# A six-block decoder on one core: order of ScalarE and GpSimd work, rope operands and shift transfers changed

## The edit

Four things are changed.

1. ScalarE: `kT` (or `raw` of k in the rope block) is copied before the second exponential, not after it; the logits and `q_bf` follow that exponential.
2. GpSimd: in a step that sends rows, the send (`dest` and two indirect transfers) comes first, then the bias add, then `k_masked`, then the norm's small operations; before, the norm came first and the send last. The copies into `kept` leave GpSimd: SyncE transfers them. The add of `h_all` to `x_all` (128 elements per step on GpSimd) is done by four operations of 1,024 elements on VectorE in the experts' step 2.
3. Rope: VectorE multiplies q by the cosines and sines straight from `in_bank`; ScalarE's copy of q into `raw` is gone. TensorE, before it overwrites `in_bank`, waits for these two readers and not for `q_bf` and `q_rows`.
4. `shift` has the half inside the head, so one transfer writes both halves: four transfers per sequence in blocks 2 and 3 (five in block 0), six before.

```diff
@@ TensorE, attention
+                    if a is not None and STAGES[an]["rope"] and not (isinstance(a, int) and a == 0):
+                        after(pe, rawk_done, a)
+                        after(pe, qprod_done, a)
+                    elif a is not None or u is not None or z is not None:
@@ ScalarE, attention
-                    if k is not None:
-                        exponential(kg, kp, 1)
...
                         if STAGES[an]["rope"]:
-                            act.activation(raw[:, ap, 2:4, :],
+                            act.activation(raw[:, ap, :, :],
                                            in_bank[:, K_COLS.start:KSW_COLS.stop].rearrange("p (j s) -> p j s", s=S),
                                            ACT.Copy).then_inc(rawk_done, 1)
-                            after(act, qprod_done, a - 1)
-                            act.activation(raw[:, ap, 0:2, :],
-                                           in_bank[:, Q_COLS.start:QSW_COLS.stop].rearrange("p (j s) -> p j s", s=S),
-                                           ACT.Copy).then_inc(rawq_done, 1)
                         else:
                             act.activation(kT[:, a4, :], in_bank[:, K_COLS], ACT.Identity,
                                            bias=col(COL_BK + an)).then_inc(k_done, 1)
...
+                    if k is not None:
+                        exponential(kg, kp, 1)
+                    if u is not None:
+                        logits(u, ug, par, o, layer_of.get(on))
+                    if a is not None and not STAGES[an]["rope"]:
+                        after(act, rowmax_ps, 2 * ag - 2)
+                        act.activation(q_bf[:, ap, :], in_bank[:, Q_COLS], ACT.Identity, ...)
@@ VectorE, attention
-                        after(dve, rawq_done, a + 1)
+                        after(dve, q_ps, ag + 1)
+                        after(dve, rawk_done, a + 1)
-                        dve.tensor_tensor(prod[:, ap, 0:2, :], raw[:, ap, 0:2, :], rope[:], ALU.mult) \
+                        dve.tensor_tensor(prod[:, ap, 0:2, :],
+                                          in_bank[:, Q_COLS.start:QSW_COLS.stop].rearrange("p (j s) -> p j s", s=S),
+                                          rope[:], ALU.mult) \
                             .then_inc(qprod_done, 1)
@@ VectorE, experts
                     if isinstance(t, int) and t == 2:
                         weights_of_choices(l)
+                        if l == 0:
+                            dve.wait_ge(resid_done, 3 * B)
+                            for c in range(4):
+                                of = slice(8 * c, 8 * c + 8)
+                                dve.tensor_tensor(x_all[:, of, :], x_all[:, of, :], h_all[:, of, :], ALU.add).then_inc(x_kept, 1)
@@ GpSimd, attention
+                    if w is not None:
+                        send()
+                    elif e is not None or r is not None:
+                        normalise()
+                    ... (the bias add, then kT of rope, then k_masked)
+                    if w is not None and (e is not None or r is not None):
+                        normalise()
-                        pool.tensor_copy(kept[:, w, 0:CHOICE.start], r_row[:, (par - SEND) % 4, 0:CHOICE.start])
-                        pool.tensor_copy(kept[:, w, CHOICE], topi[:, wp, 0:2]).then_inc(r_kept, 1)
@@ SyncE, attention
+                            low, high = shift[63:128:64, cp, :, 0, quad], shift[63:128:64, cp, :, 1, quad]
+                            if quad.start < 64:
+                                sp.dma_start(low, row).then_inc(shift_in[cp], 16)
+                            elif cn == 0 and quad.stop == S:
+                                ... (two transfers)
+                            else:
+                                sp.dma_start(shift[63:128:64, cp, :, :, quad], row.unsqueeze(1).to_broadcast([H, 2, 32])) \
+                                    .then_inc(shift_in[cp], 16)
+                    if v is not None:
+                        apart(sp, (r_sum_done, vg + 1))
+                        sp.dma_start(kept[:, v, 0:CHOICE.start], r_row[:, (par - SEND) % 4, 0:CHOICE.start]).then_inc(r_kept[(par - SEND) % 4], 16)
```

More of the change, by code:

```diff
@@ L79 @@
 ROWS_OUT = TRASH + SLOTS * 512
-TILED, DIFFS, ROUTED = (2, 38), (4, 39), (21, 42)
+TILED, DIFFS, ROUTED = (2, 39), (5, 40), (22, 43)
 N_ZERO = 2 * B
-N_KEPT = 28
-LOGITS, TOP, CHOICE, PLACES = slice(0, 16), slice(16, 24), slice(26, 28), slice(24, 26)
+N_KEPT = 30
+LOGITS, TOP, CHOICE, PLACES, TOPI = slice(0, 16), slice(16, 24), slice(28, 30), slice(24, 26), slice(26, 34)
 PACK1, PACK2 = F + FCH, F + 128
@@ L134, in build @@
         ctxT = sb("ctxT", [128, 2, S])
-        raw = sb("raw", [128, 2, 4, S])
+        raw = sb("raw", [128, 2, 2, S])
         prod = sb("prod", [128, 2, 4, S])
@@ L149, in build @@
         negmaxT = sb("negmaxT", [128, 2, 32], BF16)
-        shift = sb("shift", [128, 2, 2, H // 2, S], BF16)
+        shift = sb("shift", [128, 2, H // 2, 2, S], BF16)
         shift_row = sb("shift_row", [128, 2, PER, S], BF16)
@@ L175, in build @@
         r_xT = sb("r_xT", [128, 2, S])
-        r_row = sb("r_row", [128, 4, N_KEPT])
-        topi = sb("topi", [128, 2, 8], U32)
+        r_row = sb("r_row", [128, 4, 34])
         onehot = sb("onehot", [128, 2, 2, 16], BF16)
@@ L216, in build @@
         scattered = [sem(f"scattered{p}") for p in range(2)]
+        r_kept = [sem(f"r_kept{p}") for p in range(4)]
         gathered = [[sem(f"gathered{l}_{p}") for p in range((2, 4)[l])] for l in range(2)]
@@ L307, in shift_landed @@
             if n in MASKED:
-                return shift_in[p], (b // 2 + (B // 2 * MASKED[n] + 1)) * 96 + 16 * (n >= 2)
+                return shift_in[p], (b // 2 + (B // 2 * MASKED[n] + 1)) * (80 if n == 0 else 64) + 16 * (16 + 1) * (n >= 2)
             return shift_row_in[p], (b // 2 + (B // 2 * ROWED[n] + 1)) * 64
@@ L315, in shift_read @@
             semaphore, count = shift_landed(n, b, p)
-            return semaphore, count - (96 if n in MASKED else 64)
+            return semaphore, count - (80 if n == 0 else 64)
         def start(eng):
@@ L366, in body @@
                     mn, m_, mg, mp = sequence(segment, n_, t, par, MIX)
+                    vn, v, vg, vp = router_item(segment, n_, t, par, SEND)
                     if mn == 3 and m_ is not None:
@@ L378, in body @@
                         if cn == 1 and isinstance(c, int) and c < 2:
-                            sp.dma_start(shift[:, cp, 0, :, 64:128],
+                            sp.dma_start(shift[:, cp, :, 0, 64:128],
                                          zeros_bf[:].unsqueeze(1).to_broadcast([128, H // 2, 64])) \
@@ L386, in body @@
                                 continue
[L387 to L391, removed]
+                            low, high = shift[63:128:64, cp, :, 0, quad], shift[63:128:64, cp, :, 1, quad]
+                            if quad.start < 64:
+                                sp.dma_start(low, row).then_inc(shift_in[cp], 16)
+                            elif cn == 0 and quad.stop == S:
+                                sp.dma_start(low[:, :, 0:31], row[:, 0:31]).then_inc(shift_in[cp], 16)
+                                sp.dma_start(high, row).then_inc(shift_in[cp], 16)
+                            else:
[4 more added lines that the diff above has]
+                        sp.dma_start(kept[:, v, 0:CHOICE.start], r_row[:, (par - SEND) % 4, 0:CHOICE.start]).then_inc(r_kept[(par - SEND) % 4], 16)
                     if e is not None and STAGES[n]["mask"] == "keys":
@@ L537, in key_scores @@
                                 to = score[64 * half:64 * half + 64, 2 * pair + a, :].rearrange("p (h q) -> p h q", q=S)
-                                src = shift[rows, p, half, PER * pair:PER * pair + PER, :]
+                                src = shift[rows, p, PER * pair:PER * pair + PER, half, :]
                                 if st["mask"] == "window" and half == 0:
@@ L740, in exponential, with logits @@
                                    ACT.Exp, scale=SCALE).then_inc(exp_done, 1)
-                def logits(ug, par):
+                def logits(u, ug, par, o, ol):
                     after(act, r_logit_ps, ug + 1)
-                    after(act, r_kept, ug - 3)
-                    act.activation(r_row[:, (par - ROUTER) % 4, LOGITS], in_bank[:, LOGIT_COLS], ACT.Copy) \
-                        .then_inc(r_logit_done, 1)
+                    after(act, r_dest_done, ug - 3)
+                    if o is not None:
+                        act.wait_ge(r_kept[(par - ROUTER) % 4], (o // 4 + (8 * ol + 1)) * 16)
+                    act.activation(r_row[:, (par - ROUTER) % 4, LOGITS], in_bank[:, LOGIT_COLS], ACT.Copy).then_inc(r_logit_done, 1)
                 def body(n_, t, par):
@@ L820, in body @@
                                            bias=col(COL_BK + an)).then_inc(k_done, 1)
[L821 to L827, removed]
+                    if k is not None:
```

(63 more changed lines are left out.)

16 lines of the change are left out of this document (7 added, 9 removed).

## The program it belongs to

```python
x = x + _L0_attn_ref(_layernorm(x), ...)        # causal window of 64
x = x + _L0_xattn_ref(_layernorm(x), ctx, ...)  # cross attention, no mask
x = x + _L0_ffn_ref(_layernorm(x), ...)         # inner causal attention, then top-2 routing over 16 experts
x = x + _L1_attn_ref(_layernorm(x), ...)        # causal, rotary embedding on q and k
x = x + _L1_xattn_ref(_layernorm(x), ctx, ...)  # cross attention with a key mask
x = x + _L1_ffn_ref(_layernorm(x), ...)         # top-2 routing over 8 experts
```

## The kernel as it stood

| what | number |
|---|---|
| profiled execution, its own time | 1564.57 us |
| its span in the profile | 1562.7 us |
| busy in the span: PE, DVE, ACT, POOL | 1285.6, 963.1, 845.0, 787.1 us |
| PE and POOL busy in 50 to 225 us (block 0) | 170.43 and 73.10 of 175 us |
| PE and POOL busy in 235 to 410 us (block 1) | 153.53 and 78.30 of 175 us |
| PE and POOL busy in 440 to 640 us (block 2) | 175.82 and 152.76 of 200 us |
| PE and DVE busy in 690 to 790 us (experts of block 2) | 100.00 and 27.16 of 100 us |
| PE and DVE busy in 830 to 1020 us (block 3) | 157.86 and 144.78 of 190 us |
| PE and POOL busy in 1060 to 1250 us (block 4) | 170.87 and 127.00 of 190 us |

### Profiler output for the unedited kernel

One profiled execution on the slowest core, in us unless ns is written; L12 is line 12 of the kernel. 1 busy time (PEld: TensorE's weight loads), 2 busy tenths in 40 slices (PEclk: granted clock), 3 DMA queues, 4 the chain that ended last, 5 costly groups with the idle time before them and its releaser, 6 DMA issues.

```text
span 1562.7 us, 45963 instructions
## 1 busy us (share of the span) xinstructions
PE 1285.6 (82%) x13571; PEld 789.4 (51%) x13572; DVE 963.1 (62%) x2536; ACT 845.0 (54%) x1934; POOL 787.1 (50%) x1438
## 2 busy tenths in 40 slices
PE   3999998888998888369967888889988883999950
PEld 1455555555555554247744444445555552577740
DVE  3677777777788888332216777777888884111114
ACT  1566667666776776244414555555776762544410
POOL 2444444444457777715544444334477776254540
PEclk9899999999999999679987999999999995899985
DMA  4111114444211111146620000000011110555534
GB/s 136 44 43 48 42 58 114 109 109 109 70 30 40 35 41 36 35 134 187 192 68 12 19 17 18 18 17 9 15 34 32 28 28 30 140 155 150 145 97 136
DMA packets 109603, 108.66 MB, mean 70 GB/s; under 512 B 29940, under 2 KB 87156, under 8 KB 109236
## 3 DMA queue, kind: packets, MB, share of 16 engines
q1 hardware_dynamic: 100404, 88.60, 20.7%
q0 software_dynamic: 9088, 18.70, 3.3%
HBM read 55.53 MB, written 50.60 MB: 68 GB/s over the span
## 4 chain that ended last, share of the span: by engine, by line
PE 50%; issue 16%; POOL 11%; DVE 9%; ACT 5%; DMA 3%; SPq 2%; POOLq 1%; DVEq 1%; ACTq 0%
PE out_bank L489 16%; PE score L489 15%; PE in_bank L489 8%; PE rowmax L489 6%; DVE negmax L920 4%; POOL expert_in L1345 4%; POOL k_masked L1317 2%; ACT probs L738 2%; POOL rstd L1290 2%; PE in_bank L587 2%; DVE prod L1014 1%; PE rowmax L705 1%; PE out_bank L647 1%; PE in_bank L593 1%; DMA moved<-expert_out 1%
## 5 line engine op out<-in xcount | busy, mean ns | idle before, releaser
L920 DVE TENSOR_REDUCE negmax<-rowmax 128x8 bf16<-128x1024 f32 x320 | 391.4, 1223 | 99.2 <-PE rowmax L489 96.4
L738 ACT ACTIVATE probs<-score 128x1024 f32<-128x1024 f32 x320 | 327.9, 1025 | 86.3 <-PE score L489 85.8
L1257 POOL DMA_INDIRECT expert_out<-rows_out,out_row x156 | 150.6, 966 | 185.8 <-issue 128.2
L1317 POOL TENSOR_TENSOR k_masked<-kT,quad_head 128x512 bf16<-128x512 f32 x160 | 166.3, 1039 | 125.3 <-ACT kT L819 120.7
L872 ACT ACTIVATE hidden<-score,pack 128x512 f32<-128x512 f32 x156 | 106.4, 687 | 149.7 <-PE score L489 148.9
L489 PE MATMUL rowmax<-k_masked,q_bf 32*128 32x512 bf16 x640 | 126.5, 389 | 72.2 <-POOL k_masked L1317 39.5
L489 PE MATMUL out_bank<-probs,v_pair 128*32 128x128 f32 x5120 | 174.8, 277 | 6.1 <-issue 2.9
L489 PE MATMUL score<-q_rows,kT 32*128 32x512 f32 x1280 | 178.0, 625 | 0.0
L1280 POOL TENSOR_SCALAR vareps<-moments 128x1 f32<-128x1 f32 (+1 forms) x174 | 40.1, 230 | 258.0 <-DVE moments L989 239.3
L1345 POOL DMA_INDIRECT expert_in<-r_x,dest x128 | 132.4, 1035 | 55.9 <-issue 55.0
L489 PEld LDWEIGHTS out_bank<-probs,v_pair 128*32 128x32 f32 x5120 | 133.4, 110 | 34.1 <-issue 22.0
(11 more groups left out here) (171 smaller groups left out, 2432.6 us busy)
## 6 DMA issues: line engine op xcount, KB each, us to landing
expert_in<-hidden SPq DMA_DIRECT2D x32, 524.1 KB
tile_rows<-expert_in SPq DMA_DIRECT2D x55, 258.0 KB, 3.7
pack<-in_pack SPq DMA_DIRECT2D x39, 320.0 KB
pack<-in_pack SPq DMA_DIRECT2D x39, 258.0 KB, 3.1
shift<-negmaxT SPq DMA_DIRECT2D x544, 1.0 KB
expert_in<-hidden SPq DMA_DIRECT2D x32, 258.0 KB
moved<-expert_out SPq DMA_DIRECT2D x64, 128.0 KB, 2.0
ctxT<-in_ctx SPq DMA_DIRECT2D x64, 64.0 KB, 2.7
```

Source lines behind the costliest of these rows:

```text
L738: act.activation(probs[:, kp, 2 * PER * pair:2 * PER * pair + 2 * PER, :].rearrange("p h q -> p (h q)"), score[:, 2 * pair:2 * pair + 2, : ...
L920: dve.tensor_reduce(of_pair, rowmax[:].rearrange("p b (h k) -> p b h k", k=S), X_AXIS, ALU.max, negate=True).then_inc(max_done, 1)
L1257: pool.indirect_dma_start(out=eout[l], out_offset=bass.IndirectOffsetOnAxis(ap=out_row[:, par, r:r + 1].bitcast(U32), axis=0), in_=rows_ou ...
L1317: pool.tensor_tensor(k_masked[:, ap], kT[:, a4, :].unsqueeze(1).to_broadcast([128, PER, S]), head_of_row, ALU.mult).then_inc(k_masked_done, 1)
```

## Measured

The kernel with the change takes 1625.84 us in the median (four runs, 1601.69 to 1634.31), against 1565.08 us before (1561.94 to 1567.14). The ratio of these medians is 1.039. The profiled execution took 1618.61 us, its span is 1616.8 us.

A forecast was written before the change was run, and what follows sets the result against it. Each block was given its own limit (TensorE in block 0, GpSimd in block 2, VectorE's wait for ScalarE in block 3). Terms 10 - 15 + 6 + 9 + 4 = +14 us, 1566 to 1580; predicted 1578 us, range 1542 to 1598.

The forecast's parts named there:

- +15 us for blocks 2 and 4: Blocks 2 and 4: send ahead of the norm lengthens the steps, +6 us in block 2 and +9 us in block 4.
- -15 for block 3: Block 3: without ScalarE's copy of q, half of VectorE's 1.07 us wait goes, 0.5 us in 31 steps: -15 us.
- +10 us for block 1: Block 1: kT copy ahead of the exponential that TensorE waits for, 0.3 us more per step in 32 steps: +10 us.
- +4 for the experts: Experts of block 2: four additions in VectorE's step 2, ahead of work TensorE waits for: +4 us.
- block 4 at +9 us: Block 4: same GpSimd order as block 2 and no add to lose: +9 us.
- Block 2 at +6 us: Block 2: two-step chain with the send ahead of the norm, +0.3 us in the 21 steps that send: +6 us.
- the forecast chain: Block 2: places, send, k_masked, norm, xn, exponential, product with v, row maximum, places; 15.1 us over two steps, 7.5 per step.
- The way named to the other side: Blocks 2, 4: shorter chain, 21 steps 0.8 us shorter, block 4 unchanged, 1548 us; chance of faster by over 0.3%: 0.31.

## Afterwards

### Why the kernel became slower, and what the prediction had wrong

The direction came true, and the time was 48 us off (1578 forecast, 1625.84 measured, outside the range that ended at 1598). The direction was in good part luck: the forecast added +15 us for blocks 2 and 4 and -15 for block 3, so that its "slower" rested on +10 us for block 1 and +4 for the experts, and neither of these showed. What made the kernel slower was for the most part the clock, which had no term.

**The main cause.** GpSimd's new order in the steps that send (send, bias add, `k_masked`, norm in place of norm, `k_masked`, bias add, send) makes the step of blocks 2 and 4 longer (7.77 us in place of 7.21 in block 2), TensorE waits in each step for the normed rows, up to 1.6 us (before, for `k_masked`, up to 1.0), and in block 4 its clock falls to the 1.2 GHz level and in the end stays there for 171 us. With that order put back and all the rest of the change kept, the kernel takes 1528.2 us, 97.6 us less than with the change; with that order alone on the kernel before it takes 1659.2 us, 95.7 us more than the runs of the kernel before beside it (1563.5 us). The clock's share was measured by giving TensorE three more short matmuls per step of block 4, whose result nobody reads: the clock stayed full and the kernel took 1574.8 us, 51 us less than the change. Why the clock falls for long in block 4 and not in block 2 is open.

**The step that failed: block 4 at +9 us.** The forecast took only a longer chain at the full clock, and gave the 9 us without a working (7.5 us a step, as it had for block 2, against block 4's 6.8 before would have been 15). The profiled execution shows +66.5 us there. The chain's part can only be estimated, for few steps ran at full clock: 7.1 to 7.4 us in place of 6.7 to 7.0, about 0.45 us in 21 steps, 9 us. The rest is the clock: a step at half clock takes 10.1 to 10.3 us, with TensorE busy for 40.00 of 40 us, and with the three matmuls added that kept the clock full the block was 46.4 us shorter. No term of the sum, and no rival, had the clock in it, although a longer step with the same matmuls leaves TensorE waiting more.

**Block 2 at +6 us.** Measured +15.5 us. The mechanism was right as far as it went: ScalarE's wait for the norm in a step grew from 0.95 to 2.07 us. The send took 3.40 us from `dest` to the end of the second transfer, as assumed (3.4). The size was short in two places. The steady step is 7.77 us in place of 7.21, where the estimate of the chain (15.1 us over two steps) gave 7.5. And the first step in which a send delays the norm took 10.96 us in place of 6.19: TensorE waited 1.64 us in it and the clock was at half for 6.8 us. This makes 4.8 of the 15.5 us and had no term. There is also a second, shorter chain that was not seen: the norm behind `k_masked` waits for this step's `kT`. With the send at the end and only the norm behind `k_masked` the step is still 7.64 us; with the send first and the norm ahead of `k_masked` it is 7.74 on the mean; with the norm first and the send last, 6.88. So where GpSimd was relieved and kept its order, the step was 0.33 us shorter than before (ScalarE's new order is in that kernel too). In the trace of the change itself it is the forecast chain that holds the step: in 500 to 600 us GpSimd waits twelve times for the places before `dest`, 9.3 us in all, and before `k_masked` once, 0.2 us.

**Block 3 at -15 us.** The mechanism was right, the size too small: -25.5 us, 0.93 us a step. The wait of VectorE for ScalarE's copy fell from 1.07 to 0.53 us, as forecast. Not forecast was that the multiplication itself fell from 0.78 to 0.42 us when q came from PSUM. The wait saved (0.54) and the time saved (0.35) make 0.89 us. That this is none of GpSimd's order is shown (block 3 took 245.7 us with that order alone on the kernel before, and 220.1 with the rest of the change without it); ScalarE's order, the rope operands and the transfers were not run apart.

**Block 1 at +10 us.** Wrong: nothing changed, 5.63 us a step. The forecast counted the copy put ahead of the second exponential and not what it frees. TensorE waited 0.28 us for that exponential and now waits 0.53, but its wait of 0.35 us for `k_masked`, later in the same step, is gone. The two waits stand one behind the other on the same engine. That the one pays for the other is read from the trace; no run moves the copy alone.

**Experts at +4 us.** The four additions take 4.63 us on VectorE, ahead of the tile's rows, as was forecast, yet the stretch from the end of block 2's steps to block 3's is only 0.4 us longer. With the same additions and GpSimd's old order that stretch took 231.6 us, less than the 234.5 before. The trace shows the additions in one piece:

```profile
698.26 4.63 DVE L1156 TENSOR_TENSOR x_all<-x_all,h_all 128x1024 f32<-128x1024 f32 x4
```

What made up for them was not separated by a run. The four transfers in place of six were likewise not run alone; block 0, which has five instead of six, stayed at 6.02 us a step.

The way named to the other side, a chain shorter than estimated that ends at 1548 us, did not come about: the chain was longer than estimated.

### What to carry to other kernels

In a software pipeline an engine's order within a step is free only for work whose inputs are old and whose readers are late. Before moving a piece, write down for each piece behind it what it waits for in the same step and who waits for it in the same or the next one, and close the loop: here a relief of 0.9 us for GpSimd became a step 0.56 us longer, because the norm was put behind two pieces that wait for this step's results. And when a forecast ends in "TensorE waits more in each step", give the granted clock a term of its own: in block 4 it was worth 46 us or more, about five times the estimated 9 us of the longer chain.

### What the runs showed of the hardware

In block 4 the clock fell with far shorter waits than the falls lasted. The longest waits of TensorE there were 1.60 us (at 1121.1 us, in which the first fall begins) and 1.32 us (ending at 1170.6 us, 2.2 us before the long fall); the waits for `xn` between 1131.9 and 1155.8 us, all at full clock, were 0.69 to 0.92 us, and the second fall followed them. Once down for good it stayed down for 171 us with TensorE busy in 40.00 of 40 us. In block 2 waits of 0.53 to 1.14 us a step brought no fall in 181 us (466.3 to 647.2); the one fall there, from 459.5 to 466.3 us, came with the wait of 1.64 us. The kernel before, whose longest wait in block 4 is 1.00 us, and the one with the norm first and the send last, where it is 0.76, keep the clock full through blocks 2 and 4. But the length of the single wait does not decide alone: with `k_masked`, norm and send in this order the longest wait in block 4's steps is 0.85 us, and the clock fell four times, for 24 us in all. Three short matmuls in the waiting time of each step kept it at full through block 4 in the traced run, and the mean clock of all four runs is 0.937 to 0.940, while the change varied between 0.870 and 0.909. Which property of the activity decides is not shown; only that the falls went with the longer chain and its waits, and that the filler, which took most of the waiting time in block 4's steps, removed them there. The Trainium skill, page "TensorE: Matmul & The Clock Gate", section "A second HAM failure mode: psum-queue depth-cycling", tells of a kernel whose short idle times between groups of matmuls made the clock swing between its two levels. The falls and returns between 1121.6 and 1172.8 us agree with that; the 171 us without a return are more than that section tells.

VectorE's multiplication of 256 fp32 columns took 0.424 us with q in PSUM and 0.776 us in the median with q in SBUF, where GpSimd ran its own product of `raw` and `rope` (0.73 us) at nearly the same time. The Trainium skill, page "SBUF — State Buffer", section "SBUF: two separate sides", says that VectorE and GpSimd share one pair of SBUF ports and that a VectorE operation with two SBUF inputs is blocked while GpSimd reads there. The traces agree: with one input in PSUM the 30 operations differ by 2 ns, and `qT`, which still has two SBUF inputs, takes between 341 and 820 ns. No run gave VectorE's operation two SBUF inputs with GpSimd at rest, so the share of the port in the 0.35 us is not measured.
